# The attention output of a two-block transformer: its projection one slot later, its transposes moved, the fc1 weights buffered per layer

## The chip, the cores and the metric

The kernel runs on one core of one Trainium2 chip. The time is that of the whole program on the device, in microseconds (us), as the median of several runs; before the change it is 182.78 us (three runs, 182.6 to 182.85). A core has five engines, each with its own instruction stream: PE (TensorE, with its weight loads shown apart as PEld), DVE (VectorE), ACT (ScalarE), POOL (GpSimd) and SP (SyncE, which here only starts transfers). The engines meet at semaphores.

## The reference

Two conditioned transformer blocks (DiT) run one after the other on 8 sequences of 128 tokens and 144 channels, 16 heads of 9 channels, an MLP of 576 channels, all in float32:

```python
ada = silu(c) @ W_ada + b_ada                    # six vectors of 144 a sequence
h = modulate(layernorm(x), shift_msa, scale_msa)
q, k, v = split(h @ W_qkv + b_qkv)
o = softmax(q @ k.T / 3) @ v                     # per head
x = x + gate_msa * (o @ W_proj + b_proj)
h = modulate(layernorm(x), shift_mlp, scale_mlp)
x = x + gate_mlp * (gelu(h @ W_fc1 + b_fc1) @ W_fc2 + b_fc2)
```

## The kernel before

It is written by hand in raw instructions: each engine has a program of its own whose order is the order of the code, and every dependence is a semaphore. Tokens lie on the 128 partitions. W_qkv, W_fc1 and the activations that meet them are split into a rounded high part and a low rest, since the products are made of reduced-precision pieces.

The attention of a layer is a software pipeline of **slots** 0 to 9. A slot has pieces of several sequences on each engine. In slot i PE issues, in this order:

- T_k(i+1), T_h, T_q(i+1): transposes of K (L844), of the normed activations (L823) and of Q (L856);
- T_ot(i−2), L957: the attention values of sequence i−2, which came out of PE transposed, are turned back into bank 4;
- pair_x(i), L876 and L867: the scores from which half 0 of sequence i−1 is exponentiated, mixed with the scores from which the maxima of half 1 of sequence i are taken;
- qkv(i+2), L834; T_o(i−2), L963: the normalised output turned once more for the projection;
- pair_y(i): scores of half 1 of sequence i−1 and for the maxima of half 0 of sequence i+1;
- T_q2(i), L928: Q again, with the maxima written into it;
- project(i−2), L971, and last values(i−1), L944.

ACT turns the transposes out of PSUM (HT L445, Q1T L464, Q2T L470, OT L483, oT L489), splits q, k, v (L456, L457), exponentiates the halves (L476, "exp 0" and "exp 1" below) and makes the high parts HS of the activations (L439). DVE evacuates KT (L666), divides by the sums (`normalise`, L689 and L692), takes the negated maxima nm (L672, "nm 1" and "nm 0", of 1024 elements each), writes them into Q (L680, L681), modulates the MLP norms (L609, L619), makes the low parts of Q and K (L657), multiplies the projection by its gate (`gate`, L699) and takes the statistics of a norm (L602, L603). POOL makes the inverse deviations (L363, L364), modulates the attention norms, makes the low parts of HS (L380 to L382), splits weights (`low_weights`, L338 to L349) and adds the gated projection to x (`add_residual`, L386).

A slot also treats the norm of a coming use: sequences 0 to 7 for the attention, and those numbered 8 to 15 are the MLP norms of sequences 0 to 7. Slot 4 treats two (7 and 8), slot 5 the ninth, and so on. `stats(q)` of an MLP norm waits until `add_residual` of sequence q−8 is done (L713); those for the norms of slot i+1 stand last in DVE's slot i.

oT, o and bank 4 exist once. So T_o(n), its evacuation `evac_o(n)` on ACT, `project(n)` and `gate(n)` hand them on, and T_ot of the next sequence waits for the gate (L952). Bank 4 holds the turned values in columns 0 to 255 and the projection behind them. `keep_warm` (L817) are matmuls of 512 columns whose result nobody reads, put where PE would wait; `ada_columns` and `finish_ada` make the modulation vectors of a layer.

The slots −3 to −1 of layer 1 overlap the end of layer 0's MLP; before slot 0 of layer 0 a prologue fills the pipeline.

Of the kernel before, what the change touches and what calls it, by code (L numbers as in the profile page):

```python
# [5 lines left out]
def dit_two_blocks(nc, x, cond_t, w_ada, w_qkv, w_proj, w_fc1, w_fc2, marks, out):  # L6
# [13 lines left out]
    B, T, C = x.shape  # L20
# [27 lines left out]
    with ctx:  # L48
# [21 lines left out]
        w1 = sb("w1", [P, 3, MT * P], F32R)  # L70
# [19 lines left out]
        QK = sb("QK", [P, 3, 2, H * HP], F32R)  # L90
# [19 lines left out]
        ada_bank = [fc1_bank[0], b5]  # L110
# [103 lines left out]
        FIRST_NORMS = 3  # L214

# [8 lines left out]
        def _(sp):  # L224
# [70 lines left out]
            for half in range(2):  # L295
                load_ada(1, half)
            store_ada(0)
            load_mod1(0)
            sp.wait_ge(cleared, 3)
            load_fc1(0)  # L300
            load_proj(0)

            for l in range(L):
# [20 lines left out]
        def _(pool):  # L324
# [7 lines left out]
            def low_weights(l, part, raw, w, n, hi, ready):  # L332

                pieces = [slice(c, min(c + P, n)) for c in range(0, n, P)]
# [11 lines left out]
                else:  # L346
# [3 lines left out]
                    last.then_inc(ready, 1)  # L350
# [37 lines left out]
            def slot(l, i):  # L388
# [37 lines left out]
        def _(act):  # L426
            def high_weights(part, l, raw, w, n, arrived, hi):

                act.wait_ge(arrived, 32 * (l + 1))
                if part == 0:  # L430
                    nc.scalar.copy(split_hi[:, 0:n], raw[:, 1, 0:n]).then_inc(hi, 1)
# [15 lines left out]
            def split_qkv(n):  # L447
# [5 lines left out]
                for k, slot in ((0, 0), (1, D)):  # L453
                    src = b5[:, k * C:(k + 1) * C].rearrange("p (h d) -> p h d", d=D)
                    dst = heads(QK[:, n % 3, k, :])[:, :, slot:slot + 2 * D].rearrange("p h (s d) -> p h s d", d=D)
                    nc.scalar.copy(dst, src.unsqueeze(2).broadcast_to([P, H, 2, D]))  # L456
# [54 lines left out]
            def slot(l, i):  # L511
                q0, n0 = 2 * B * l, B * l
                for q in transposes(i)[0:1]:
# [8 lines left out]
                if i in (1, 2):  # L522
                    high_weights(i - 1, l, raw_1, w1, MT * P, raw_1_in, w1_hi)
# [4 lines left out]
                if 0 <= i - 1 < B:  # L528
# [19 lines left out]
                for q in transposes(i)[1:]:  # L548
                    evac_htm(q0 + q, n0 + q - B)
# [41 lines left out]
        def _(dve):  # L591
# [60 lines left out]

            def low_qk(n):
                dve.wait_ge(split_done, n + 1)
                for k, slot in ((0, 2 * D), (1, 0)):
                    v = heads(QK[:, n % 3, k, :])
                    last = nc.vector.tensor_tensor(v[:, :, slot:slot + D],  # L657
                                                   b5[:, k * C:(k + 1) * C].rearrange("p (h d) -> p h d", d=D),
                                                   v[:, :, D:2 * D].bitcast(F32), ALU.subtract)
                last.then_inc(lo_done, 1)  # L660
# [15 lines left out]
            def split_max(n):  # L676
                v = by_row(QK[:, n % 3, 0, :])
# [6 lines left out]
            def normalise(n):  # L684
# [3 lines left out]
                dve.wait_ge(t4_done, n + 1)  # L688
                link(nc.vector.reciprocal(r, v[:, :, :, D:D + 1]))  # L689
# [30 lines left out]
            def slot(l, i):  # L720
# [3 lines left out]
                if 0 <= i + 1 < B and (l > 0 or i > 0):  # L724
# [466 lines left out]
```

## Time and profile before

| what | before |
|---|---|
| median of three runs | 182.78 us |
| the profiled execution | 182.71 us |
| its span in the trace | 180.9 us |
| PE busy | 161.5 us (89%) |
| PE weight loads | 130.7 us (72%) |
| DVE busy | 119.5 us (66%) |
| ACT busy | 116.0 us (64%) |
| POOL busy | 99.4 us (55%) |

The span runs from the first to the last instruction of the profiled execution; 1.81 us of its time lie outside. Shares are of the span. The DMA engines moved 67 GB/s on average.

### The profile page before, as it was taken

Reading aid. Unit: us, or ns where it says so; the run is one execution under the profiler, and the core shown is the slowest. Engines: PE = TensorE matmul, PEld = TensorE weight load, DVE = VectorE, ACT = ScalarE, POOL = GpSimd, SP = SyncE. Lnnn points to the kernel's source line nnn. Section 1 sums busy time; section 2 is a strip of 40 time slices with the busy share of each in tenths; the row PEclk is TensorE's granted clock in tenths of the full one; section 3 lists DMA queues with packets and bytes.
Section 4 is the critical chain, followed back from the end, with each engine's and each line's share of the span. In section 5 each row is a group of like instructions: output and inputs, shape, how many; then the busy total and the mean of one; then the engine's idle time right before and its main releaser. Section 6 shows DMA issues by size and latency. Waiting matters only on the chain.

```text
span 180.9 us, 5081 instructions
## 1 busy us (share of the span) xinstructions
PE 161.5 (89%) x1830; PEld 130.7 (72%) x1830; DVE 119.5 (66%) x327; ACT 116.0 (64%) x247; POOL 99.4 (55%) x274
## 2 busy tenths in 40 slices
PE   7896879999898999888898989999799999889994
PEld 6465667787686767677686978788587777678993
DVE  6669479899797656435145987989977866334222
ACT  3344578897687675764356676987777667764330
POOL 8654356998935639543776354888944325540000
PEclk9999999999999999999999999999999999999999
DMA  5909731233230005037000002330230000000111
GB/s 137 295 30 244 258 77 32 73 98 97 79 95 4 0 25 182 23 85 222 0 0 4 2 0 76 101 101 26 76 100 4 0 4 0 5 0 16 33 36 49
DMA packets 10134, 12.15 MB, mean 67 GB/s; under 512 B 878, under 2 KB 9718, under 8 KB 10110
## 3 DMA queue, kind: packets, MB, share of 16 engines
q1 hardware_dynamic: 9790, 11.76, 21.6%
q8 instruction: 15, 0.25, 0.5%
q10 hardware_dynamic: 320, 0.07, 0.2%
q14 instruction: 9, 0.07, 0.1%
HBM read 11.01 MB, written 0.81 MB: 65 GB/s over the span
## 4 chain that ended last, share of the span: by engine, by line
PE 51%; POOL 18%; DVE 12%; ACT 8%; issue 7%; DMA 1%; POOLq 0%; DVEq 0%; ACTq 0%
PE bank L1006 8%; PE S L988 8%; PE S L876 6%; PE bank L944 6%; DVE nm L672 5%; PE bank L823 4%; PE bank L817 3%; POOL rstd L364 3%; PE bank L971 3%; POOL w L349 2%; POOL w L345 2%; PE bank L844 2%; PE bank L834 2%; PE bank L928 2%; ACT Pr L476 2%
## 5 line engine op out<-in xcount | busy, mean ns | idle before, releaser
L672 DVE TENSOR_REDUCE nm<-S 128x8 f32<-128x1024 f32 x32 | 38.8, 1219 | 1.8 <-PE S L867 1.3
L476 ACT ACTIVATE Pr<-S 128x1024 f32<-128x1024 f32 x32 | 33.0, 1032 | 3.3 <-PE S L876 3.0
L380 POOL TENSOR_TENSOR HS<-hf,HS 128x128 fp32r<-128x128 f32 x29 | 13.4, 463 | 31.1 <-ACT HS L439 31.1
L876 PE MATMUL S<-Q2T,KT 32*128 32x128 f32 x256 | 21.1, 282 | 3.8 <-DVE nm L672 2.6
L876 PEld LDWEIGHTS S<-Q2T,KT 32*128 32x128 f32 x256 | 16.9, 185 | 9.7 <-ACT Pr L476 6.9
L1006 PE MATMUL bank<-w,GE 128*128 128x144 f32 (+1 forms) x160 | 22.7, 290 | 1.0 <-DVE HS L644 0.9
L988 PE MATMUL S<-HTM,w 128*128 128x512 f32 x80 | 23.1, 414 | 0.1
L1006 PEld LDWEIGHTS bank<-w,GE 128*128 128x128 f32 (+1 forms) x160 | 21.1, 190 | 2.1 <-ACT GE L504 1.3
L867 PE MATMUL S<-KT,Q1T 27*128 27x128 f32 x256 | 19.8, 283 | 0.5 <-ACT Q1T L464 0.5
L364 POOL TENSOR_TENSOR rstd<-veps,mhalf 128x1 f32<-128x1 f32 x32 | 17.6, 550 | 2.7
L944 PE MATMUL bank<-Pr,V 128*32 128x128 f32 x512 | 18.1, 277 | 0.3 <-ACT Pr L476 0.2
L823 PE MATMUL bank<-ident_r,HS 128*128 128x128 f32 x96 | 13.9, 254 | 4.1 <-POOL HS L382 2.1
L834 PE MATMUL bank<-wq,HT 128*128 128x432 f32 x64 | 16.5, 379 | 0.4 <-ACT HT L445 0.2
L867 PEld LDWEIGHTS S<-KT,Q1T 27*128 27x128 f32 x256 | 15.6, 185 | 1.1 <-issue 0.9
L363 POOL TENSOR_SCALAR veps<-mv 128x1 f32<-128x1 f32 x32 | 6.8, 212 | 17.4 <-DVE mv L603 15.6
L504 ACT ACTIVATE GE<-S 128x512 f32<-128x512 f32 (+1 forms) x20 | 11.2, 605 | 7.9 <-PE S L988 7.9
L657 DVE TENSOR_TENSOR QK<-bank,QK 128x144 fp32r<-128x144 f32 x32 | 8.3, 302 | 11.5 <-ACT V L457 11.4
L439 ACT CAST HS<-hf 128x144 fp32r<-128x144 f32 x32 | 10.4, 324 | 8.5 <-DVE hf L619 5.2
L988 PEld LDWEIGHTS S<-HTM,w 128*128 128x128 f32 x80 | 13.8, 188 | 2.5 <-ACT GE L504 0.4
L944 PEld LDWEIGHTS bank<-Pr,V 128*32 128x32 f32 x512 | 12.5, 109 | 3.7 <-ACT Pr L476 1.1
L823 PEld LDWEIGHTS bank<-ident_r,HS 128*128 128x128 f32 x96 | 10.0, 140 | 7.0 <-issue 4.2
L456 ACT CAST QK<-bank 128x288 fp32r<-128x288 f32 x32 | 11.2, 407 | 5.7 <-PE bank L834 5.7
(100 smaller groups left out, 336.4 us busy)
## 6 DMA issues: line engine op xcount, KB each, us to landing
MOD<-ada_scratch SPq DMA_DIRECT2D x12, 432.0 KB, 3.6
MOD<-ada_scratch SPq DMA_DIRECT2D x2, 864.0 KB, 6.8
wada<-in_w_ada SPq DMA_DIRECT2D x4, 216.0 KB, 4.2
raw<-in_w_fc SPq DMA_DIRECT2D x2, 288.0 KB
w<-in_w_fc SPq DMA_DIRECT2D x2, 288.0 KB
out_x<-X SPq DMA_DIRECT2D x8, 72.0 KB, 1.6
raw_q<-in_w_qkv SPq DMA_DIRECT2D x2, 216.0 KB
X<-in_x SPq DMA_DIRECT2D x1, 360.0 KB, 4.6
```

What stands on the lines that cost most here:

```text
L364: nc.gpsimd.tensor_tensor(rstd[:, q % 2:q % 2 + 1], veps[:, q % 2:q % 2 + 1], mhalf[:], ALU.pow).then_inc(rstd_done, 1)
L380: nc.gpsimd.tensor_tensor(hs[:, LO_A:LO_A + P], h[:, 0:P], hs[:, 0:P].bitcast(F32), ALU.subtract)
L456: nc.scalar.copy(dst, src.unsqueeze(2).broadcast_to([P, H, 2, D]))
L476: nc.scalar.activation(Pr[:, half * HALF:(half + 1) * HALF], S2[:], ACT.Exp, scale=SCALE).then_inc(exp_done[half], 1)
L672: nc.vector.tensor_reduce(nm[:, n % 2, half * H // 2:(half + 1) * H // 2], s1_bank(b, half)[:].rearrange("p (h t) -> p h t", t=T), AX.X, A ...
L823: last = nc.tensor.transpose(b5[:, k * T:(k + 1) * T].bitcast(F32R), HS[:, q % 2, k * P:(k + 1) * P], ident_r[:])
L834: last = nc.tensor.matmul(b5[:, 0:3 * C], HT[:, h, :], wq[:, w, :], start=(k == 0), stop=(k == 3))
L867: last = nc.tensor.matmul(s1_bank(b, half)[:, k * BANK + g * T:k * BANK + (g + 1) * T], Q1T[r, n % 2, c], KT[r, n % 3, c], start=True, sto ...
L876: last = nc.tensor.matmul(S2[:, k * BANK + g * T:k * BANK + (g + 1) * T], KT[r, n % 3, c], Q2T[r, c], start=True, stop=True)
L944: last = nc.tensor.matmul(b7[HP * g:HP * (g + 1), half * T:(half + 1) * T], V[:, n % 4, HP * h - ODD * k:HP * (h + 1) - ODD * k], Pr[:, p ...
L988: last = nc.tensor.matmul(fc1_bank[k % 4], w1[:, w, m * P:(m + 1) * P], HTM[:, g, h, :], start=(s == 0), stop=(s == 3))
L1006: last = nc.tensor.matmul(fc2_bank(l, b)[:, 0:C], GE[0:rows, g, m, c:c + T], w2[0:rows, m, :], start=(m == 0), stop=(m == MT - 1))
```

## The change

- On PE pair_x comes ahead of T_ot; the projection goes one slot later, as project(i−3) behind qkv; T_o(i−2) goes to the slot's end. Slot 7 holds what is left over (project(4), T_o(5), project(5)); slots 8 and 9 are as before. T_ot now waits for the evacuation of oT one sequence back, T_o for the gate.
- On ACT `evac_o(i−3)` stands behind the evacuation of Q1T and ahead of exp 0. The copies of q and k become one instruction. The layout of QK is changed for this.
- On DVE `normalise` goes behind nm 1, and `gate(i−3)` ahead of it. The low parts of q and k become one instruction.
- On POOL `add_residual` follows as (i−3).
- w1, the split fc1 weight, has a buffer per layer. Layer 0's is split in the prologue and POOL's slots 1 and 2 (before: POOL's slots 2 to 4, ACT's slots 1 and 2); layer 1's on DVE and ACT in slots −2 and −1 (before: POOL's slots 2 to 4 of layer 1).
- `ada_columns(1)` and `finish_ada(1)` move from slot 7 of layer 0 to the prologue, with the transfers around them; a memset of GE moves from the prologue to POOL's slot 3.
- Slot 0 of layer 0 is written out in the prologue; slot 1 there begins with pair_x. `keep_warm` gets fewer repeats in several places, none in slot 0.
- ACT gets code to evacuate KT, under a condition that is false for every sequence.

```diff
@@ PE, slot @@
+                if 0 < i < B and (l > 0 or i > 1):
+                    pair_x(i, n)
                 if 0 <= i - 2 < B:
                     transpose_ot(l, i - 2, n - 2)
-                if 0 < i < B:
-                    pair_x(i, n)
                 if i == B:
                     fc1(l, 0, 0)
                 if i > 0 and 0 <= i + 2 < B:
                     qkv(l, i + 2, q0 + i + 2, n + 2)
+                if 0 <= i - 3 < B - 3:
+                    project(l, i - 3, n - 3)
                 if B - 2 <= i < B:
                     pe.wait_ge(ht_evac, q0 + i + 4)
-                    keep_warm(b5, 3)
-                if l + 1 < L and i == B - 1:
-                    ada_columns(l + 1)
-                if 0 <= i - 2 < B:
+                    keep_warm(b5, 2)
+                if i in (B, LAST):
                     transpose_o(n - 2)
...
-                if 0 <= i - 2 < B:
+                if i in (B, LAST):
                     project(l, i - 2, n - 2)
+                if i == B - 1:
+                    transpose_o(n - 2)
...
                         values(i - 1, n - 1, half)
+                if 0 <= i - 2 < B - 3:
+                    transpose_o(n - 2)
+                if i == B - 1:
+                    project(l, i - 2, n - 2)
@@ PE, transpose_ot, transpose_o and transpose_q2 @@
                 if b > 0:
-                    pe.wait_ge(mul_done, n)
+                    pe.wait_ge(o_evac, n)
+                    pe.wait_ge(mul_done, n if b >= B - 2 else n - 1)
...
                 pe.wait_ge(norm_done, n + 1)
+                if n > 0:
+                    pe.wait_ge(mul_done, n)
...
-                if b == 0 or b >= B - 2:
-                    keep_warm(b6, 2)
+                if b >= B - 2:
+                    keep_warm(b6, 1)
@@ ACT, slot @@
                     evac_q1(n0 + i + 1)
-                if i in (1, 2):
-                    high_weights(i - 1, l, raw_1, w1, MT * P, raw_1_in, w1_hi)
+                if 0 <= i - 3 < B - 3:
+                    evac_o(n0 + i - 3)
+                if l > 0 and i in (-2, -1):
+                    high_weights(i + 2, l, raw_1, w1[:, l, :, :], MT * P, raw_1_in, w1_hi)
...
-                if l + 1 < L and i == B - 1:
-                    finish_ada(l + 1)
-                if 0 <= i - 2 < B:
+                if i in (B, LAST):
                     evac_o(n0 + i - 2)
@@ DVE, slot and normalise @@
-                if 0 <= i - 2 < B:
+                if i == LAST:
                     normalise(n - 2)
                 if 0 <= i < B and (l > 0 or i > 0):
                     neg_max(i, n, 1)
...
                     split_max(n)
+                if 0 <= i - 3 < B - 3:
+                    gate(n - 3, i - 3)
+                if 0 <= i - 2 < B - 1:
+                    normalise(n - 2)
...
-                if 0 <= i - 2 < B:
+                if i >= B - 1:
                     gate(n - 2, i - 2)
                 for q in norms(i + 1) if i < LAST else [2 * B - 1]:
                     stats(l, q)
+                if l > 0 and i in (-2, -1):
+                    low_weights(l, i + 2)
@@ POOL, slot @@
-                if 2 <= i < 5:
-                    low_weights(l, i - 2, raw_1, w1, MT * P, w1_hi, w1_ready)
+                for q in norms(i):
+                    low_part(q0 + q)
+                if 0 <= i - 3 < B - 3:
+                    add_residual(n - 3, i - 3)
+                if i >= B - 1:
+                    add_residual(n - 2, i - 2)
                 if 6 <= i < 9 and l + 1 < L:
                     low_weights(l + 1, i - 6, raw_q, wq, 3 * C, wq_hi, wq_ready)
-                for q in norms(i):
-                    low_part(q0 + q)
-                if 0 <= i - 2 < B:
-                    add_residual(n - 2, i - 2)
+                if l == 0 and i == 1:
+                    low_weights(0, 2, raw_1, w1[:, 0, :, :], MT * P, w1_hi, w1_ready, 0, 3)
+                if l == 0 and i == 2:
+                    low_weights(0, 2, raw_1, w1[:, 0, :, :], MT * P, w1_hi, w1_ready, 3)
```

**PE, slot 3 of layer 0.** The rows run from the transposes at the slot's start to the values at its end; the four pairs of scores of pair_x and of pair_y read alike, and two rows of each stand for eight. First the order before:

```order
L844 MATMUL bank<-ident_r,QK 128x128 x4
L823 MATMUL bank<-ident_r,HS 128x128 x3
L856 MATMUL bank<-ident_r,QK 128x128 x4
L957 MATMUL bank<-consts,OT 128x4x32 x2
L876 MATMUL S<-Q2T,KT 128x128 x2
...
L834 MATMUL bank<-wq,HT 128x432 x4
L963 MATMUL bank<-consts,o 128x128 x2
L876 MATMUL S<-Q2T,KT 128x128 x2
...
L928 MATMUL bank<-ident_r,QK 128x128 x4
L971 MATMUL bank<-wp,oT 128x144 x2
L944 MATMUL bank<-Pr,V 32x128 x16
```

Then the changed kernel's order in the same slot:

```order
L911 MATMUL bank<-ident_r,QK 128x128 x4
L890 MATMUL bank<-ident_r,HS 128x128 x3
L923 MATMUL bank<-ident_r,QK 128x128 x4
L943 MATMUL S<-Q2T,KT 128x128 x2
...
L1027 MATMUL bank<-consts,OT 128x4x32 x2
L901 MATMUL bank<-wq,HT 128x432 x4
L1043 MATMUL bank<-wp,oT 128x144 x2
L943 MATMUL S<-Q2T,KT 128x128 x2
...
L995 MATMUL bank<-ident_r,QK 128x128 x4
L1011 MATMUL bank<-Pr,V 32x128 x16
L1035 MATMUL bank<-consts,o 128x128 x2
```

The turning back of OT (L957, now L1027) went from ahead of pair_x to behind it, the projection (L971, now L1043) from behind T_q2 to ahead of pair_y, and the turning of o (L963, now L1035) from behind qkv to the slot's last place.

**DVE, the end of slot 4 and the start of slot 5.** nm is a maximum, h1m and hf the modulation of an MLP norm, tmp the gate, bst and mv the statistics of norm 9, rs and o the division by the sums. Before:

```order
L672 TENSOR_REDUCE nm<-S 128x8
L609 SCALAR_TENSOR_TENSOR h1m<-X,mv,MOD 128x144
L619 SCALAR_TENSOR_TENSOR hf<-h1m,rstd,MOD 128x144
L699 TENSOR_TENSOR tmp<-bank,MOD 128x144
L602 BN_STATS bst<-X 128x6
L603 BN_AGGR mv<-bst 128x2
L666 CAST KT<-bank 128x512
L689 RECIPROCAL rs<-bank 128x16
L692 TENSOR_TENSOR o<-bank,rs 128x144
L672 TENSOR_REDUCE nm<-S 128x8
```

In the changed kernel, the same stretch:

```order
L727 TENSOR_REDUCE nm<-S 128x8
L657 SCALAR_TENSOR_TENSOR h1m<-X,mv,MOD 128x144
L667 SCALAR_TENSOR_TENSOR hf<-h1m,rstd,MOD 128x144
L650 BN_STATS bst<-X 128x6
L651 BN_AGGR mv<-bst 128x2
L721 CAST KT<-bank 128x512
L727 TENSOR_REDUCE nm<-S 128x8
L735 CAST QK<-nm 128x4x4
L736 TENSOR_TENSOR QK<-nm,QK 128x4x4
L756 TENSOR_TENSOR tmp<-bank,MOD 128x144
L746 RECIPROCAL rs<-bank 128x16
L749 TENSOR_TENSOR o<-bank,rs 128x144
```

The gate and the division moved behind the first maximum of slot 5; the statistics stay last in slot 4.

**POOL, slot 4, from the modulated norm 7 on.** hf and HS belong to norms 7 and 8, w to the fc1 split; the last row in each is add_residual, of sequence 2 before and of sequence 1 after. Before:

```order
L375 TENSOR_TENSOR hf<-h,MOD 128x144
L349 TENSOR_TENSOR w<-raw,w 128x128 x5
L380 TENSOR_TENSOR HS<-hf,HS 128x128
L381 TENSOR_TENSOR HS<-hf,HS 128x16
L382 CAST HS<-HS 128x16
...
L386 TENSOR_TENSOR X<-X,tmp 128x144
```

In the changed kernel:

```order
L388 TENSOR_TENSOR hf<-h,MOD 128x144
L393 TENSOR_TENSOR HS<-hf,HS 128x128
L394 TENSOR_TENSOR HS<-hf,HS 128x16
L395 CAST HS<-HS 128x16
...
L399 TENSOR_TENSOR X<-X,tmp 128x144
```

The five pieces of the fc1 split are gone from this slot, and the sum onto x behind the two low parts belongs to the sequence before.

## Rows read from the trace of the kernel before

**Rows 1.** Slots 2, 3, 4, 5, 7; 7 of layer 1: us, busy (xcount), PE clock, DMA.

```profile
28.80:34.95 6.15, 5.89 (x95) 4.85 (x92) 5.22 (x13) 5.54 (x12) 4.97 (x15) 1.00 0.25 77
34.95:41.01 6.06, 5.82 (x96) 4.87 (x92) 5.43 (x14) 5.10 (x11) 5.52 (x14) 1.00 0.24 76
41.01:47.36 6.35, 6.03 (x96) 4.80 (x92) 5.99 (x15) 5.18 (x11) 5.73 (x16) 1.00 0.39 121
47.36:54.47 7.11, 6.21 (x99) 5.15 (x95) 5.93 (x16) 5.41 (x12) 3.80 (x14) 1.00 0.20 62
...
61.61:68.38 6.77, 6.66 (x97) 4.71 (x93) 3.60 (x10) 4.73 (x9) 3.53 (x10) 1.00 0.07 20
...
144.29:150.21 5.92, 5.79 (x81) 4.32 (x77) 3.59 (x11) 3.93 (x7) 2.04 (x7) 1.00 0.01 3
```

**Rows 2.** Timeline of PE in slot 3: start, duration, instruction [idle before, releaser].

```profile
35.91 0.41 PE L957 MATMUL bank<-consts,OT 128*128 128x128 f32 x2
36.25 0.33 PE L876 MATMUL S<-Q2T,KT 32*128 32x128 f32 x2
...
36.85 1.05 PE L834 MATMUL bank<-wq,HT 128*128 128x432 f32 x4
37.74 0.39 PE L963 MATMUL bank<-consts,o 128*128 128x128 f32 x2
38.37 0.32 PE L876 MATMUL S<-Q2T,KT 32*128 32x128 f32 x2 [0.24 <-DVE nm L672]
...
39.34 0.72 PE L971 MATMUL bank<-wp,oT 128*128 128x144 f32 x4
39.99 1.08 PE L944 MATMUL bank<-Pr,V 128*32 128x128 f32 x32
```

**Rows 3.** Timeline of ACT in slot 3.

```profile
36.15 0.59 ACT L464 CAST Q1T<-bank 128x512 fp32r<-128x512 f32 x1
36.95 1.03 ACT L476 ACTIVATE Pr<-S 128x1024 f32<-128x1024 f32 x1 [0.21 <-PE S L876]
...
38.69 0.41 ACT L489 COPY oT<-bank 128x256 f32<-128x256 f32 x1
```

**Rows 4.** Timeline of ACT in slot 2.

```profile
30.00 0.59 ACT L464 CAST Q1T<-bank 128x512 fp32r<-128x512 f32 x1
30.48 0.74 ACT L433 CAST w<-raw 128x640 fp32r<-128x640 f32 x1
```

**Rows 5.** Timeline of DVE from the end of slot 4 through slot 5.

```profile
47.49 0.29 DVE L602 BATCH_NORM_STATS2 bst<-X 128x6 f32<-128x144 f32 x1
...
47.93 0.69 DVE L666 CAST KT<-bank 128x512 fp32r<-128x512 f32 x1
49.58 0.26 DVE L689 RECIPROCAL rs<-bank 128x16 f32<-128x16 f32 x1 [0.96 <-PE bank L957]
...
50.22 1.23 DVE L672 TENSOR_REDUCE nm<-S 128x8 f32<-128x1024 f32 x1
...
51.80 0.36 DVE L609 SCALAR_TENSOR_TENSOR h1m<-X,mv,MOD 128x144 f32<-128x144 f32 x1
52.20 0.37 DVE L619 SCALAR_TENSOR_TENSOR hf<-h1m,rstd,MOD 128x144 f32<-128x144 f32 x1
```

**Rows 6.** Timeline of ACT in slot 5, the exponential of half 1.

```profile
52.82 1.02 ACT L476 ACTIVATE Pr<-S 128x1024 f32<-128x1024 f32 x1
```

**Rows 7.** Timeline of POOL: the low part of norm 8 and add_residual.

```profile
48.35 0.46 POOL L380 TENSOR_TENSOR HS<-hf,HS 128x128 fp32r<-128x128 f32 x1
...
49.08 0.50 POOL L386 TENSOR_TENSOR X<-X,tmp 128x144 f32<-128x144 f32 x1
```

**Rows 8.** Timeline of PE: pair_y in slot 1, T_h in slot 5, fillers in slot 0 of layer 1.

```profile
26.32 0.33 PE L876 MATMUL S<-Q2T,KT 32*128 32x128 f32 x2 [0.68 <-ACT Pr L476]
...
48.55 0.42 PE L823 MATMUL bank<-ident_r,HS 128*128 128x128 f32 x3 [0.66 <-POOL HS L382]
...
101.53 0.73 PE L817 MATMUL bank<-warm 128*128 128x512 f32 x2
```

More of the change, by code:

```diff
@@ L330, in link, with low_weights @@
                 pool.wait_ge(pool_step, steps[0])
-            def low_weights(l, part, raw, w, n, hi, ready):
-                pieces = [slice(c, min(c + P, n)) for c in range(0, n, P)]
+            def low_weights(l, part, raw, w, n, hi, ready, first=0, end=None):
+                pieces = [slice(c, min(c + P, n)) for c in range(0, n, P)][first:end]
                 if part == 0:
@@ L452, in split_qkv, with evac_kt @@
                     act.wait_ge(pv_done[1], n - 3)
[L453 to L456, printed above, removed]
+                src = b5[:, 0:2 * C].rearrange("p (k h d) -> p k h d", d=D, k=2)
+                nc.scalar.copy(both(n, 0, D, 2 * D).rearrange("p k h (s d) -> p k h s d", d=D),
+                               src.unsqueeze(3).broadcast_to([P, 2, H, 2, D]))
                 nc.scalar.copy(heads(V[:, n % 4, :])[:, :, 0:D],
                                b5[:, 2 * C:3 * C].rearrange("p (h d) -> p h d", d=D)).then_inc(split_done, 1)
+            def evac_kt(n):
+                act.wait_ge(tk_done, n + 1)
+                if n >= 3:
+                    act.wait_ge(s2_done[1], n - 2)
+                nc.scalar.copy(KT[:, n % 3, :], b6[:]).then_inc(kt_evac, 1)
             def evac_q1(n):
@@ L502, in gelu @@
                     act.wait_ge(fc2_done, GB * (gg - 1))
+                if gg == 0 and m == MT - 1:
+                    act.wait_ge(pool_cleared, 2)
                 rows = P if m < MT - 1 else FR
@@ L651, in low_weights_first, with low_weights @@
                                                in1=raw_q[:, 1, :], op0=ALU.mult, op1=ALU.add).then_inc(wq_rest_ready, 1)
+            def low_weights(l, part):
+                dve.wait_ge(w1_hi, 2 * l + 1 + part)
+                if part == 0:
+                    nc.vector.scalar_tensor_tensor(out=w1[:, l, 2, :], in0=split_hi[:].bitcast(F32), scalar=neg_low[:],
+                                                   in1=raw_1[:, 1, :], op0=ALU.mult, op1=ALU.add)
+                else:
+                    nc.vector.tensor_tensor(w1[:, l, 1, :], raw_1[:, 0, :], w1[:, l, 0, :].bitcast(F32),
+                                            ALU.subtract).then_inc(w1_ready, 1)
             def low_qk(n):
                 dve.wait_ge(split_done, n + 1)
[L655 to L660, printed above, removed]
+                nc.vector.tensor_tensor(both(n, 2 * D, 0, D),
+                                        b5[:, 0:2 * C].rearrange("p (k h d) -> p k h d", d=D, k=2),
+                                        both(n, D, D, D).bitcast(F32), ALU.subtract).then_inc(lo_done, 1)
             def evac_kt(n):
@@ L1033, in slot @@
                 q0, n = 2 * B * l, B * l + i
+                if l == 0 and i == 1:
+                    pair_x(i, n)
                 if 0 <= i + 1 < B:
@@ L1113, in _ @@
             qkv(0, 1, 1, 1)
-            keep_warm(b4, 2)
+            ada_columns(1)
+            keep_warm(b6, 3)
+            transpose_k(0, 1, 1)
+            transpose_q(1, 1)
+            pe.wait_ge(lo_done, 2)
+            transpose_h(2)
+            pe.wait_ge(max_done[1], 1)
+            keep_warm(spare, 2)
+            transpose_q2(0, 0)
+            pair_y(0, 0)
+            qkv(0, 2, 2, 2)
+            pe.wait_ge(ada_ready, L)
+            keep_warm(b4, 3)
             for l in range(L):
-                for i in range(LAST + 1):
+                for i in range(1 if l == 0 else 0, LAST + 1):
                     slot(l, i)
```

96 lines of the change are left out of this document (68 added, 28 removed).

## The prediction

> **What bounds the kernel now.** I read the page's busy shares first: PE is busy for 89% of the span, no other engine for more than 66%. An average hides the stages, so next came the stretches from slot to slot [rows 1]. In slots 2 and 3 PE works 5.89 us of 6.15 and 5.82 of 6.06: a gap of about 0.25. In slot 5 it works 6.21 of 7.11, a gap of 0.90. The granted clock is 1.00 (the 2.4 GHz level) in every row. So in an ordinary slot little is to be won by moving PE's work, and any wait that is put ahead of PE is paid almost in full. PE's timeline says what the gap of slot 3 is: 0.24 us before pair_y, released by DVE's maximum [rows 2]. The gap of slot 5 is mainly 0.66 at T_h, released by POOL's low part [rows 8], which stood behind POOL's weight split. The chain of waits, read last, runs through PE for half of its length, then POOL, DVE and ACT: all four hand on in turn.
>
> **The moved turning of OT (slots 3 and 4, both layers).** I count from the start of slot 3, 34.95. pair_x now comes where T_ot stood, at 35.91, so 0.96; it takes 0.60 (36.25 to 36.85), to 1.56 [rows 2]. T_ot must then wait for oT of the sequence before. ACT turns that out behind Q1T, which started at 36.15, so 1.20 [rows 3]; the next instruction behind a Q1T starts 0.48 after it [rows 4]; the oT copy takes 0.41 [rows 3]. That ends at 2.09, and with 0.04 for the hand-over (from the qkv that follows pair_x to exp 0 it was 0.10, 36.85 to 36.95; I take less, since a copy has no drain of matmuls) 2.13. PE stands still for 0.57.
> From there T_ot 0.34, qkv 0.89 (36.85 to 37.74), project 0.65 (39.34 to 39.99) [rows 2]: pair_y starts at 4.01, where it was 3.42. The wait of 0.24 for the maximum goes, but the new one is longer and stands ahead of it. Exp 1 starts 0.70 after its scores do, as exp 0 did (36.25 to 36.95), at 4.71, and lasts 1.02 [rows 2, 3, 6]: 5.73. Before, the projection lay between T_q2 and the values and covered this; now half 1 of the values waits for it. Add the hand-over, 0.06, half of the values' 1.02 (39.99 to 41.01), and T_o, priced as T_ot, 0.34: 6.64. **Slot 3: +0.58.** Slot 4 was 6.35, because its exp 1 came late already; the same 6.64 makes **+0.29**. Bounds: nothing of the wait is hidden and slot 4 pays as much as slot 3 (+0.58); or oT comes at 1.6 and both gain the old wait (−0.24).
>
> **Slot 5.** Two things act here.
> *The gate and the division behind the first maximum.* project ends at 4.01 by the sum above; then the gate, 0.29, the division 0.64 (49.58 to 50.22), h1m and hf of norm 9, 0.77 (51.80 to 52.57), and high part and exponential, 0.25 behind hf as before (52.57 to 52.82) [rows 5, 6]. The gate is of the shape and price of the statistics' first instruction, 0.29. Exp 1 starts at 6.0 instead of 5.46, ends at 7.0; hand-over, values and T_o add 0.06, 0.51 and 0.34: 7.93, **+0.82**. This bound holds if DVE comes on time.
> *The statistics of norm 9.* They stand last in DVE's slot 4 and need x of sequence 1. Before, add_residual(1) was done in POOL's slot 3; now it is in POOL's slot 4, behind the low part of norm 8, whose hf DVE makes at the end of its own slot 4. With slot 4 ending at 6.64, DVE's last maximum ends near 6.67, hf follows at 7.4 (0.77), the high part on ACT at 7.7, the low part 0.73 (48.35 to 49.08) and add_residual 0.50 [rows 7]: 9.0. The statistics take 0.44 (47.49 to 47.93) [rows 5]: 9.4, which is 2.8 in slot 5. All of that while KT of slot 5 stands queued behind them on DVE; without KT no scores of the next sequence, and behind KT waits nm 1, behind nm 1 pair_y. KT 0.69 to 3.5, nm 1 1.23 to 4.72, its writing into Q 0.35 (51.45 to 51.80), gate 0.29, division 0.64, h1m and hf 0.77, 0.25 to exp 1 [rows 5, 6]: 7.02; exp 1 to 8.04; the same 0.91 behind it to 8.95: +1.84. I take **+1.5**, nearer the upper value, since that chain is of measured pieces, and less than it because T_h of POOL's weight split no longer waits its 0.66 [rows 8] and some of slot 4's figures may come earlier.
>
> **Slots 2, 6 and 7.** Slot 2 loses its projection, 0.65 of PE [rows 2], and the high part of w1 on ACT, 0.74 [rows 4]; the exponential chain sets its end as in slot 3, so between 0 and −0.65: **−0.3**. Slot 6 keeps one of each: 0. Slot 7 gets one projection more, +0.65, loses half of a 0.73 pair of fillers [rows 2, 8], −0.37, and project(5) at its end waits for ACT, which turns oT behind Q2T: 0.48 and 0.41 [rows 3, 4], less the values under them; I take 0.7 (bounds 0 and 0.89): **+1.0** in layer 1. Layer 0's slot 7 loses the modulation columns of layer 1, which are the 0.85 between its 6.77 and layer 1's 5.92 [rows 1]: **+0.15** there.
>
> **Starts.** Pair_y of slot 1 waited 0.68 for an exponential [rows 8]; with pair_x first and slot 0 unrolled that goes: **−0.6** (bounds 0 and −1.0, if the moved modulation columns hide as well). In slot 0 of layer 1 the fillers go, two of together 0.73 [rows 8], and the maximum that they bridged still has to come: **−0.3** (0 to −0.7).
>
> **Costed at nothing.** POOL's splitting of w1 in the prologue and in slots 1 and 2: POOL works 4.97 of 6.15 in slot 2 with the split in it [rows 1]; its nearest row is ACT's piece of 640 elements, 0.74 [rows 4], so three parts wholly uncovered would be 2.2. DVE's two splits of 640 elements in slots −2 and −1, by the 1.23 of a 1024-element pass [rows 5] 0.77 each, stand behind statistics that wait on the MLP; uncovered, 1.5 in all. KT stays on DVE. The copies of q and k on ACT, and their low parts on DVE, are each merged without fewer elements.
> The Trainium skill, Perfetto Trace Analysis, section Optimizing Scalar/DVE Operations, says that grouping operations helps an engine that is saturated, and that an unsaturated one which makes others wait is better served by splitting them. No row here is of a merged copy; slot 3's 5.43 busy of 6.06 on DVE is no saturation [rows 1]. By its figures a merged pair saves an estimated 0.05 on ACT and 0.12 on DVE a slot, 0.8 to 1.9 us over 16 slots if one or the other lay on the path, and the sum would be 186.3 to 185.2.
>
> **Sum.** Layer 0: −0.6 −0.3 +0.58 +0.29 +1.5 +0.15 = +1.62. Layer 1, whose slots I price alike: −0.3 −0.3 +0.58 +0.29 +1.5 +1.0 = +2.77. Together +4.39 on the profiled execution's own 182.71 (180.9 of span and 1.81 around it): **187.1 us**. The median of the runs shown, 182.78, is 0.07 above it, nothing in this.
>
> **Rivals.**
> *Faster: the waits are covered.* If oT is copied by 1.8 of a slot rather than 2.09, T_ot waits no longer than pair_y did, and if the statistics come before KT is due, POOL's relief decides. Then slots 3 and 4 lose 0.24 four times, slot 5 its 0.66 twice: −0.96 −1.32, with the starts −0.9, slots 2 −0.6 and slots 7 +1.15: **180.1 us**. For it: the wait of slot 5 stood behind the weight split that POOL's slot 4 loses, and ACT has 5.10 of 6.06 to do in slot 3, so it has room to be early [rows 1]. Against: the copy stands behind Q1T in the code, and Q1T cannot start before T_q ends. 0.18.
> *Slower, without the statistics' wait.* Slot 5 costs 0.82 twice instead of 1.5: **185.8 us**, 0.20. It decides if add_residual(1) ends before DVE's hf pair does, that is if POOL finds HS earlier than 7.7.
> *Nothing to see.* Gains of starts and POOL equal the losses: **182.8 us**, 0.05.
> *The clock falls.* Fillers go and PE gets waits of 0.57 a slot. In rows 1 slot 5 had 0.90 of gaps and stayed at 1.00, so I give it 0.03; one slot at the 1.2 GHz level would add up to its 5.8 of PE's work: beyond **190 us**.
> The Trainium skill, TensorE: Matmul & The Clock Gate, section A second HAM failure mode, tells of short idle stretches between groups of matmuls that make the clock fall and rise. No run here shows a row at the lower level.
> *The forecast*, with both waits: 0.54.
>
> **From this to the numbers.** A change of 0.2%, 0.37 us, is about what a measurement of this kernel can tell from none. Faster 0.18, same 0.05, slower 0.77. For 8 in 10 the range takes the slower cases and the near half of the faster one: 181.0 to 189.2; the forecast's own, from slot 5's 0.82 and 1.84 and slot 7's 0 and 0.89, is 185.0 to 188.2.
>
> **What would show it.** Right: in slots 3 and 4 PE idle ahead of L1027, released by the oT copy of L521, 0.5 to 0.6 us; slots of 6.6; in slot 5 DVE idle ahead of the statistics, released by POOL's add_residual, and PE idle for KT or nm behind it; PE idle ahead of the last project in slot 7. Wrong: no wait at L1027, or statistics that end before the T_k of slot 5; then the time falls towards 180. A granted clock below 1.00 would make all of it moot.

## The result and the profile after

The changed kernel takes **187.68 us** (four runs, 187.58 to 187.92), the kernel before 182.78 (three runs, 182.60 to 182.85): a ratio of 1.027 with a 95% interval of 1.025 to 1.029. It is slower by 4.9 us; 187.1 was forecast. Here and below, an execution more than 1.5% longer than the fastest of the same kernel is left out of medians and ranges. The profiled execution took 187.58, its span is 185.8. Against the span before that is +4.9, and the time lies in a few places. The page's first line and its row of the clock:

```profile
span 185.8 us, 5058 instructions
...
PEclk9999999999969999999999999999999999999999
```

One digit of the clock is no 9. The stretches of the slots, with the columns of [rows 1], are slots 2, 3, 4, 5, 7 and 8 of layer 0, then 0, 5 and 7 of layer 1:

```profile
27.63:33.34 5.71, 5.32 (x91) 4.25 (x88) 4.70 (x10) 4.84 (x10) 4.64 (x13) 1.00 0.31 82
33.34:39.69 6.35, 5.84 (x94) 4.86 (x93) 5.49 (x13) 5.11 (x11) 4.27 (x11) 1.00 0.26 72
39.69:46.03 6.34, 5.83 (x93) 4.85 (x92) 5.41 (x14) 5.12 (x11) 4.33 (x12) 1.00 0.37 121
46.03:55.47 9.44, 7.23 (x96) 6.02 (x96) 6.43 (x17) 5.86 (x13) 3.92 (x12) 0.87 0.15 47
62.76:69.54 6.78, 5.72 (x80) 4.30 (x80) 3.03 (x9) 4.80 (x10) 2.87 (x9) 1.00 0.13 43
69.54:76.58 7.04, 6.08 (x71) 4.46 (x69) 3.61 (x13) 3.43 (x6) 5.83 (x17) 1.00 0.00 0
99.22:106.40 7.18, 6.25 (x63) 5.69 (x64) 6.05 (x12) 4.68 (x10) 4.38 (x12) 1.00 0.02 3
132.67:141.22 8.55, 6.34 (x96) 5.19 (x96) 6.41 (x17) 5.75 (x13) 3.19 (x10) 1.00 0.20 55
148.19:154.95 6.76, 5.69 (x80) 4.29 (x80) 3.04 (x9) 4.36 (x9) 1.97 (x6) 1.00 0.01 2
```

[rows 1] has most of the same stretches before; those of slot 8 of layer 0 and of slots 0 and 5 of layer 1 were:

```profile
68.38:74.09 5.71, 5.71 (x72) 4.53 (x68) 3.00 (x9) 3.71 (x7) 5.29 (x15) 1.00 0.45 155
96.86:103.60 6.74, 6.69 (x65) 6.05 (x66) 5.70 (x12) 4.66 (x11) 3.66 (x12) 1.00 0.01 4
130.02:137.15 7.13, 6.21 (x99) 5.15 (x95) 5.92 (x17) 5.41 (x12) 3.79 (x14) 1.00 0.21 65
```

Slot 5 grew by 2.33 us in layer 0 (7.11 before) and by 1.42 in layer 1 (7.13). Slot 3 grew by 0.29, slot 4 by nothing, slot 7 of layer 1 by 0.84; slot 2 shrank by 0.44. Two losses had not been priced: slot 8 of layer 0, 5.71 before, grew by 1.33, and slot 0 of layer 1, 6.74 before, by 0.44. The start gained: slot 2 begins at 27.63, before at 28.80.

**Slot 3, the moved turning of OT.** PE's timeline, then ACT's:

```profile
35.52 0.41 PE L1027 MATMUL bank<-consts,OT 128*128 128x128 f32 x2 [0.44 <-issue]
35.68 1.04 PE L901 MATMUL bank<-wq,HT 128*128 128x432 f32 x4
36.56 0.65 PE L1043 MATMUL bank<-wp,oT 128*128 128x144 f32 x4
37.14 0.33 PE L943 MATMUL S<-Q2T,KT 32*128 32x128 f32 x2
```

```profile
34.55 0.59 ACT L496 CAST Q1T<-bank 128x512 fp32r<-128x512 f32 x1
35.03 0.39 ACT L521 COPY oT<-bank 128x256 f32<-128x256 f32 x1
...
37.84 1.02 ACT L508 ACTIVATE Pr<-S 128x1024 f32<-128x1024 f32 x1
```

Q1T starts 1.21 into the slot, oT ends at 2.08, T_ot starts at 2.18: as worked out, 1.20, 2.09 and 2.13. The trace puts PE's 0.44 down to "issue"; the copy that ends 0.10 earlier is what it needs, as ot_copy_first below shows. What follows was shorter than priced: from T_ot to pair_y 1.62 instead of 1.88. T_ot starts 0.16 ahead of qkv here; the 0.34 of the forecast was its distance to pair_x, which followed it before.

**Slots 4 and 5, the statistics of norm 9.** DVE, POOL and PE:

```profile
46.21 0.37 DVE L667 SCALAR_TENSOR_TENSOR hf<-h1m,rstd,MOD 128x144 f32<-128x144 f32 x1
48.26 0.31 DVE L650 BATCH_NORM_STATS2 bst<-X 128x6 f32<-128x144 f32 x1 [1.68 <-POOL X L399]
...
48.71 0.67 DVE L721 CAST KT<-bank 128x512 fp32r<-128x512 f32 x1
49.30 1.21 DVE L727 TENSOR_REDUCE nm<-S 128x8 f32<-128x1024 f32 x1
```

```profile
47.01 0.46 POOL L393 TENSOR_TENSOR HS<-hf,HS 128x128 fp32r<-128x128 f32 x1 [1.95 <-ACT HS L466]
...
47.74 0.49 POOL L399 TENSOR_TENSOR X<-X,tmp 128x144 f32<-128x144 f32 x1
```

```profile
50.66 0.32 PE L943 MATMUL S<-Q2T,KT 32*128 32x128 f32 x2 [0.76 <-DVE nm L727]
52.78 0.55 PE L890 MATMUL bank<-ident_r,HS 128*128 128x128 f32 x3 [1.00 <-DVE QK L713]
53.27 1.94 PE L1011 MATMUL bank<-Pr,V 128*32 128x128 f32 x32
...
139.78 1.32 PE L1011 MATMUL bank<-Pr,V 128*32 128x128 f32 x32
```

This is the forecast chain: DVE idles 1.68 us for POOL's add_residual, which stands behind the low part of norm 8, and that waited for the norm's high part; KT, the maxima, PE's pair_y (0.76) and the slot's second T_h (1.00) follow late. The values then take 1.94; in slot 5 of layer 1, the last row, they take 1.32. Stretches of one microsecond in layer 0 show why: the clock was granted at half, the 1.2 GHz level.

```profile
51.00:52.00 1.00, 0.79 (x16) 0.57 (x12) 0.93 (x5) 0.00 (x0) 0.00 (x0) 1.00 0.84 270
53.00:54.00 1.00, 1.00 (x19) 0.84 (x22) 0.86 (x1) 1.00 (x3) 1.00 (x4) 0.50 0.00 0
55.00:56.00 1.00, 1.00 (x10) 0.87 (x6) 0.00 (x0) 0.37 (x1) 0.49 (x1) 0.50 0.00 0
57.00:58.00 1.00, 0.56 (x17) 0.45 (x18) 0.42 (x2) 1.00 (x4) 0.00 (x0) 1.00 0.00 0
```

Layer 1's slot 5 has the same waits (0.75 and 0.98) and a clock of 1.00. The difference of the two, 9.44 − 8.55 = 0.9 us, is about what the low level cost there; a little more lies at the start of slot 6.

**The two places not priced.** In slot 8 of layer 0, POOL now does its split of the next qkv weight behind add_residual, so ahead of the deviations of norms 12 and 13 instead of behind them; PE's values wait for an exponential that is queued on ACT behind the high part of norm 13. POOL, then PE:

```profile
70.67 1.61 POOL L357 TENSOR_TENSOR wq<-raw_q,split_lo 128x128 fp32r<-128x128 f32 x4
...
72.63 0.55 POOL L377 TENSOR_TENSOR rstd<-veps,mhalf 128x1 f32<-128x1 f32 x1
```

```profile
76.00 0.64 PE L1011 MATMUL bank<-Pr,V 128*32 128x128 f32 x16 [0.96 <-ACT Pr L508]
```

In slot 0 of layer 1, one of DVE's splits and a small cast of POOL start together, and the cast takes four times as long:

```profile
99.56 0.81 POOL L395 CAST HS<-HS 128x16 fp32r<-128x16 f32 x1
```

```profile
99.52 0.79 DVE L708 TENSOR_TENSOR w<-raw,w 128x640 fp32r<-128x640 f32 x1
```

```profile
100.51 0.42 PE L890 MATMUL bank<-ident_r,HS 128*128 128x128 f32 x3 [0.75 <-POOL HS L395]
```

**Slot 7.** Forecast was a wait of PE ahead of the slot's last project, for ACT's copy of oT. In layer 1 the trace has no idle time there; PE waits earlier, ahead of the second half of the values, for exp 1:

```profile
153.70 0.64 PE L1011 MATMUL bank<-Pr,V 128*32 128x128 f32 x16 [0.67 <-ACT Pr L508]
154.45 0.76 PE L1043 MATMUL bank<-wp,oT 128*128 128x144 f32 x4
```

### The profile page after: what moved, and what is told of

It reads as the page before. It is cut to its first block, busy times and chain, and to the rows that moved or that the text cites. A ratio compares the mean times of both kernels' runs of the same rounds, so it can differ in the third digit from the quotient of the medians.

```text
span 185.8 us, 5058 instructions
## 1 busy us (share of the span) xinstructions
PE 161.0 (87%) x1823; PEld 130.0 (70%) x1823; DVE 117.2 (63%) x313; ACT 115.4 (62%) x231; POOL 94.7 (51%) x259
## 4 chain that ended last, share of the span: by engine, by line
PE 51%; DVE 20%; issue 11%; POOL 8%; ACT 7%; DVEq 1%; POOLq 0%; ACTq 0%
PE bank L1078 7%; DVE nm L727 7%; PE S L1060 7%; PE bank L1011 6%; PE S L943 5%; PE bank L901 5%; ACT Pr L508 4%; PE bank L890 4%; PE bank L1043 3%; PE S L884 3%; PE bank L911 2%; PE bank L1035 2%; PE bank L923 2%; DVE hf L667 2%; POOL rstd L377 2%
## 5 line engine op out<-in xcount | busy, mean ns | idle before, releaser
L1011 PE MATMUL bank<-Pr,V 128*32 128x128 f32 x512 | 20.8, 287 | 4.7 <-ACT Pr L508 4.3
L376 POOL TENSOR_SCALAR veps<-mv 128x1 f32<-128x1 f32 x32 | 7.3, 227 | 19.4 <-DVE mv L651 18.0
L481 ACT CAST QK<-bank 128x576 fp32r<-128x576 f32 x16 | 10.6, 662 | 7.4 <-PE bank L901 7.1
L650 DVE BATCH_NORM_STATS2 bst<-X 128x6 f32<-128x144 f32 x32 | 9.7, 304 | 8.5 <-POOL X L399 8.4
```

Source lines behind the costliest of these rows:

```text
L1011: last = nc.tensor.matmul(b7[HP * g:HP * (g + 1), half * T:(half + 1) * T], V[:, n % 4, HP * h - ODD * k:HP * (h + 1) - ODD * k], Pr[:, p ...
```

## The experiments

Times are medians; slots are read from each run's profile. Runs of the kernel before beside them lay between 181.6 and 184.9, so differences under a microsecond are read from the slots and not from the medians.

**One cause at a time.** The residual on POOL:

```diff
-                for q in norms(i):
+                for k, q in enumerate(norms(i)):
+                    if k == 1 and 0 <= i - 3 < B - 3:
+                        add_residual(n - 3, i - 3)
                     low_part(q0 + q)
-                if 0 <= i - 3 < B - 3:
+                if 0 <= i - 3 < B - 3 and len(norms(i)) == 1:
                     add_residual(n - 3, i - 3)
```

> The changed kernel with one edit on POOL: where a slot has two norms (slot 4), add_residual stands between their two low parts and no longer behind both. Theory (the statistics of norm 9, last in DVE's slot 4, wait for that residual, and KT and the maxima of slot 5 queue behind them): DVE's wait of 1.68 us ahead of the statistics goes; slot 5 of layer 1 falls from 8.55 to about 7.9, that of layer 0 from 9.44 to about 7.9 since the clock has no long wait to fall in; about 2.1 us faster than the changed kernel, 185.6. Rival (slot 5 is set by gate and division behind the first maximum): slot 5 stays within 0.3 and the time within 0.5 of 187.7.

185.05 us (184.40 to 185.57). The stretches of slot 5 in the two layers:

```profile
46.72:54.20 7.48, 6.15 (x96) 5.16 (x96) 6.38 (x17) 5.62 (x13) 2.74 (x9) 1.00 0.22 59
131.05:138.68 7.63, 6.27 (x97) 5.16 (x96) 6.51 (x17) 5.76 (x13) 2.75 (x9) 1.00 0.22 61
```

The statistics follow hf without a wait (47.18, behind 46.90), slot 5 falls by 1.96 and 0.92, and the clock of layer 0 stays at 1.00. This wait was most of slot 5's loss; +0.37 and +0.50 of it remain. The clock of the whole run was 1.00 in three of the four runs and 0.99 in one; the changed kernel had 0.99 in all four.

The oT copy on ACT:

```diff
+                if 0 <= i - 3 < B - 3:
+                    evac_o(n0 + i - 3)
                 for q in transposes(i)[0:1]:
...
                     evac_q1(n0 + i + 1)
-                if 0 <= i - 3 < B - 3:
-                    evac_o(n0 + i - 3)
```

> The changed kernel with one edit on ACT: the copy of oT of the sequence before stands first in the slot, no longer behind HT and Q1T. Theory (T_ot's wait of 0.45 us in slots 3 to 6 is for this copy and is on the path): the wait goes, slots 3, 4 and 6 fall by 0.3 to 0.45 in both layers, in all 2 to 3 us: 185.2. Rival (the wait returns at the next place, ahead of pair_y for the maximum or ahead of the values for exp 1): slots 3 and 4 within 0.1 of 6.35, 187.5. Other rival: HT and Q1T come 0.4 later and PE pays that: slower than 187.7.

186.57 us (three runs, 186.50 to 187.52; the profiled execution itself took 189.84). Its slots 3 and 4 of layer 0, where the clock was 1.00, and PE in slot 4:

```profile
33.35:39.22 5.87, 5.79 (x94) 4.86 (x93) 5.10 (x12) 5.23 (x11) 4.27 (x11) 1.00 0.24 78
39.22:45.71 6.49, 5.78 (x94) 4.85 (x92) 5.92 (x16) 5.23 (x11) 4.31 (x12) 1.00 0.39 118
```

```profile
44.94 0.65 PE L1011 MATMUL bank<-Pr,V 128*32 128x128 f32 x16 [0.71 <-ACT Pr L508]
```

Each theory holds in a slot: slot 3 shrinks by 0.48 and is now shorter than before the change (5.87 to 6.06), while in slot 4 the wait returns as 0.71 us ahead of the values, for exp 1. In layer 1 it returns as 0.44, and slot 4 shrinks by 0.11. The wait for oT is real, but ending it alone was worth about 1 us where 2 to 3 were expected.

The splits:

```diff
@@ POOL, slot @@
                         modulate(q0 + q, l, q)
+                if 6 <= i < 9 and l + 1 < L:
+                    low_weights(l + 1, i - 6, raw_q, wq, 3 * C, wq_hi, wq_ready)
...
-                if 6 <= i < 9 and l + 1 < L:
-                    low_weights(l + 1, i - 6, raw_q, wq, 3 * C, wq_hi, wq_ready)
@@ DVE, slot @@
-                if l > 0 and i in (-2, -1):
-                    low_weights(l, i + 2)
+                if l > 0 and i in (6, 7):
+                    low_weights(l, i - 6)
```

> The changed kernel with two edits at places far apart. POOL's splits of the next layer's qkv weight (slots 6 to 8 of layer 0) stand ahead of the low parts again, as before; DVE's two splits of the fc1 weight move from slots -2 and -1 of layer 1 to its slots 6 and 7. Theory: in slot 8 of layer 0 values wait 0.96 us for an exponential that stands behind the high part of norm 13, whose deviation POOL makes only after a split of 1.6; with the split ahead slot 8 falls from 7.04 to about 5.7. In slot 0 of layer 1 the wait of 0.75 at T_h is for a POOL cast that took 0.81 instead of 0.20 while DVE split the weight; it falls to 0.2 or less. Together 1.7 to 2.0 faster: 185.8. Rival (project(5) at the end of slot 7 makes slot 8 late; POOL's cast is slow by itself): under 0.5 faster.

190.46 us (188.83 to 190.62): slower, although both places came out as the theory had it. Slot 8 of layer 0 took 5.87 (from 7.04), slot 0 of layer 1 6.54 (from 7.18), and POOL's cast was 0.20 again:

```profile
98.72 0.20 POOL L395 CAST HS<-HS 128x16 fp32r<-128x16 f32 x1
```

What went wrong was my new place: the second split, last in DVE's slot 7 of layer 1, stands behind statistics that wait for the slot's last projection. DVE reaches it at 155.11, when PE is already in slot 8 (from 153.47), and fc1 of slot 8 waits for it.

```profile
156.00 1.72 PE L1060 MATMUL S<-HTM,w 128*128 128x512 f32 x4 [1.11 <-issue]
```

Behind that wait the clock was at the lower level (0.50 from 158 to 162 us) and slot 8 of layer 1 took 10.16 instead of 5.87. So the second split went to slot 6 alone:

```diff
-                if l > 0 and i in (-2, -1):
-                    low_weights(l, i + 2)
+                if l > 0 and i in (-2, 6):
+                    low_weights(l, 0 if i < 0 else 1)
```

> The changed kernel with DVE's second fc1 split of layer 1 moved from slot -1 to the end of slot 6 as its only edit. Theory (POOL's cast of 0.81 us beside that split is what T_h waits 0.75 for): the cast is 0.20 again, the wait is gone, slot 0 of layer 1 falls from 7.18 to about 6.5, and slots 6 to 8 of layer 1 stay as they were: 187.0. Rival (the split costs as much in slot 6): 187.7.

188.61 us, 186.53 to 189.29, clock 0.97 to 1.00. Slot 0 of layer 1 took 6.54, and slots 6 to 8 of that layer 6.95, 6.76 and 5.87, as forecast. But slots 6 and 7 of layer 0, which the edit does not touch, took 7.82 and 8.72 with a clock as low as 0.55: in this execution the low level came not only in slot 5 (8.93) but there as well. The median says nothing of the edit; the slot does.

The order on DVE:

```diff
+                for q in split_norms(i)[0] if i < B else []:
+                    if q >= B:
+                        scale_mlp(q0 + q, l, q - B)
+                        shift_mlp(q0 + q, l, q - B)
                 if 0 <= i - 3 < B - 3:
                     gate(n - 3, i - 3)
                 if 0 <= i - 2 < B - 1:
                     normalise(n - 2)
-                for q in split_norms(i)[0]:
+                for q in split_norms(i)[0] if i >= B else []:
```

> The changed kernel with the modulation of the MLP norm ahead of gate and division as its only edit. Theory (the late hf holds exp 1 in slots 5 to 7 whatever else waits): slots 6 and 7 lose 0.4 to 0.7 each in both layers, slot 5 0.5 and in layer 0 perhaps the fall of the clock: 2 to 3.5 us, 184.5 to 185.5. Rival (it helps only where the other waits are gone, and the statistics' wait still sets slot 5): under 1 us, 187.

184.85 us (184.11 to 186.07). Slots 6 and 7 of layer 1 fell from 6.97 and 6.76 to 6.25 and 6.12; the waits ahead of the values, 0.76 and 0.67, are gone. Slot 5 stayed long (9.50 and 8.31): there the statistics decide. Right on slots 6 and 7, wrong on slot 5.

**Fillers against the clock.** In slot 5, PE:

```diff
+                if i == 5:
+                    pe.wait_ge(kt_evac, n + 2)
+                    keep_warm(b6, 2)
                 if 0 <= i <= B:
                     pair_y(i, n)
```

> The changed kernel with two matmuls of 512 columns whose result nobody reads, in slot 5 of each layer where PE waits 0.75 us for the maximum ahead of pair_y. Theory (layer 0's slot 5 is 0.9 longer than layer 1's only since the clock fell to the 1.2 GHz level after these waits): layer 0's slot 5 falls from 9.44 to 8.5 with the clock at 1.00, layer 1's stays at 8.55; 186.8. Rival (the fillers end late and push pair_y back, or the clock falls all the same behind the wait of 1.00 at T_h): 187.5 or more.

187.67 us. The fillers covered the wait they were put in (0.76 to 0.28), and the clock fell all the same behind the wait of 0.98 at T_h: slot 5 of layer 0 took 9.29. From that T_h on:

```profile
52.11:57.00 4.89, 4.16 (x52) 3.63 (x52) 2.99 (x6) 2.83 (x6) 1.96 (x6) 0.65 0.02 6
```

The rival holds. Taking the cause of the waits away (the residual) kept the clock in that profile, though a wait of 0.89 at this T_h was left; covering one of them did not. Fillers in both waits were not tried.

**The order and the rest apart.** All of the attention's order as before, all else as in the change; the core of the edit:

```diff
-                if 0 <= i - 3 < B - 3:
-                    project(l, i - 3, n - 3)
...
+                if 0 <= i - 2 < B:
+                    project(l, i - 2, n - 2)
@@ POOL @@
-                if 0 <= i - 3 < B - 3:
-                    add_residual(n - 3, i - 3)
-                if i >= B - 1:
+                if 0 <= i - 2 < B:
                     add_residual(n - 2, i - 2)
```

> The changed kernel with the attention's order of before on PE, ACT and DVE and with add_residual(i-2) on POOL (project behind T_q2, turning of OT ahead of pair_x, division ahead of the first maximum), but with the new prologue, the fc1 buffers, the merged copies and the fillers of the changed kernel. Theory (the new order costs, the prologue and the moved splits gain): start -1.2, slot 5 without T_h's wait for POOL -0.5 in each layer, slots 3 and 4 as before, against +1.0 to +1.7 from the splits of the middle: 181.5 to 182.5. Rival (the order is not what costs): above 185.

180.49 us (179.55 to 180.60), 0.989 of the kernel before (0.983 to 0.995), a microsecond below what was expected. Its slot 5 in both layers, and slot 0 of layer 1:

```profile
46.74:53.04 6.30, 6.05 (x98) 5.08 (x94) 5.58 (x13) 5.34 (x11) 2.85 (x10) 1.00 0.22 70
94.23:102.75 8.52, 7.76 (x63) 7.13 (x64) 6.40 (x12) 4.70 (x10) 4.37 (x12) 0.80 0.01 3
128.88:135.17 6.29, 6.05 (x98) 5.08 (x94) 5.93 (x16) 5.36 (x11) 2.84 (x10) 1.00 0.25 74
```

So the new order as written costs 7.2 us (187.68 to 180.49), the low clock that came with it included, and all the rest of the change together gains 2.3. Slot 5 without POOL's weight split is 0.81 and 0.84 shorter than before, more than the 0.66 at T_h; but slot 4 of layer 0 is 0.37 longer (6.72), so that the two slots gain 0.44 in layer 0 and 1.03 in layer 1. Slot 0 of layer 1 kept its wait of 0.75 and had a low clock. The late split removes both:

> The kernel with the attention's order of before and the new prologue and buffers, with DVE's second split of layer 1's fc1 weight (640 elements, 0.79 us) moved from slot -1 to the end of slot 6 of layer 1. Theory (in slot -1 it lengthens a POOL cast from 0.20 to 0.81 us and so PE's T_h by 0.75, and behind that wait the clock was seen at the 1.2 GHz level): slot 0 of layer 1 falls from 8.52 to about 6.6, 1.5 to 2 us faster than 180.49: 178.5 to 179. Rival (the cast and the clock have other causes): slot 0 stays above 8 and the time at 180.5.

178.55 us (178.30 to 179.01); slot 0 of layer 1:

```profile
94.18:100.73 6.55, 6.24 (x63) 5.70 (x64) 5.43 (x11) 4.67 (x10) 3.75 (x12) 1.00 0.01 4
```

**The new order mended.** Residual, oT copy and POOL's split of the diffs above together; then hf first as well; then the late split as well:

> The changed kernel with three edits together: add_residual between the low parts in slot 4, the oT copy first on ACT, POOL's split of the next qkv weight ahead of the low parts. Theory (three causes that add up, shown so far as 2.6, 0.5 to 0.7 and, in the trace, 1.2): 183.0 to 183.6, slots 3 at 5.9, slot 5 at 7.2 to 7.6, slot 8 of layer 0 at 5.9. Rival (each only uncovers the next wait, exp 1 behind the late high part above all): 184.5 or more.

183.08 us (181.94 to 184.49), slots 3 at 5.86, slot 8 of layer 0 at 5.87, slot 5 of layer 0 at 6.99: the theory's sum held. Layer 1's later slots in this profile had a clock down to 0.64 and are not read.

> The same three edits and one more on DVE: in slots up to 7 the modulation of the MLP norm (h1m, hf) stands ahead of gate and division, which in the change stand between the first maximum and it. Theory (in slots 5 to 7 exp 1 waits on ACT for the high part of a norm that waits for gate and division, and these for the projection behind qkv): hf comes 0.8 earlier, waits ahead of the values for exp 1 (0.66 to 0.76 in slots 6 and 7 of the changed kernel) shrink by half or more, 1 to 2 us less than with the three edits: 181.5 to 182.5. Rival (T_o at the slot's end then waits for the division, which is now later): no gain over the three edits.

179.68 us (178.54 to 180.37): 3.4 less, where 1 to 2 were expected. Slots 5 to 7 of layer 0 fell from 6.99, 6.98 and 6.80 to 6.88, 6.26 and 6.22, in all 1.4; part of the rest may be the clock, which was below 1.00 in most runs with three edits, and at 1.00 in this profile.

> The new attention order with all five edits: residual between the low parts, oT copy first, POOL's split ahead of the low parts, hf ahead of gate and division, and DVE's second fc1 split moved to slot 6 of layer 1. Theory (the five are independent places; the last takes the 0.76 us wait at T_h in slot 0 of layer 1 away): 0.6 to 0.8 less than the four, 178.9 to 179.1, within 0.5 of the old order with the same late split (178.55). Rival (the split in slot 6 delays the maximum of slot 7, which the new order does not cover): 179.7 or more.

**178.01 us** (177.41 to 178.53), 0.969 of the kernel before (0.962 to 0.977): faster than both kernels, and 1.7 below the four edits where 0.6 to 0.8 was expected. Against the old order with the late split it is 0.5 less, and the runs overlap. In the two profiles the mended order is shorter in slots 2, 3 and 6 of both layers, by 0.19 to 0.66 each, and longer in slots 5 and 7, by 0.22 to 0.60 each: in the end the new order itself gained hardly anything. Slots 3 and 5 of layer 0:

```profile
33.52:39.38 5.86, 5.78 (x94) 4.85 (x93) 5.12 (x12) 5.21 (x11) 4.27 (x11) 1.00 0.30 78
45.90:52.77 6.87, 6.03 (x96) 5.22 (x96) 6.04 (x16) 5.74 (x13) 2.76 (x9) 1.00 0.20 64
```

## Why the prediction was right, and where its terms were off

The direction, the size and the chief mechanism were right: the time came out 0.6 us above the forecast, inside its own range. Several terms were off, and one had the wrong mechanism.

- **The statistics of norm 9** wait for add_residual behind norm 8's low part: forecast to free DVE for KT 2.8 into slot 5, measured 2.68 (48.71 − 46.03). Layer 1's +1.42 met the +1.5. Layer 0's +2.33 did not: the clock, a rival on which I put 0.03 and up to 5.8 us, added 0.9. It did not take the place of the forecast mechanism but came on top of it. In pool_residual_first the wait is gone and slot 5 has neither.
- **The wait of T_ot**: 0.57 forecast, 0.44 measured, and the pieces behind it 0.26 shorter. So slot 3 lost 0.29 and not 0.58, slot 4 nothing instead of 0.29. Mis-sized, by adding up distances between starts from the old order, where another instruction followed: pair_x behind T_ot (0.34; 0.16 to qkv), the values behind project (0.65; 0.58 to pair_y).
- **Slot 7**: +0.01 and +0.84 against +0.15 and +1.0, near in size by luck. The 0.7 for the last project did not come; PE waited 0.67 for exp 1, which stood behind hf, and hf behind the gate and the division. With hf first that wait is gone and slot 7 of layer 1 takes 6.12, 0.20 above before. I had priced this delay in slot 5 only.
- **Slot 6** was priced at nothing: −0.17 in layer 1, +0.15 in layer 0, where the low clock still held at its start (0.94 over the slot). That too is partly luck: in layer 1 two waits of 0.41 and 0.34 went, and two of 0.45 and 0.76 came.
- **Slot 2**: −0.44 and −0.42 against −0.3.
- **Start**: −1.17 by slot 2 against −0.6, the lower bound of the range being −1.0.
- **Costed at nothing, wrongly**: the slots behind 7. I moved POOL's qkv split past add_residual without asking what POOL does next; the deviation of norm 13 came late, +1.33. And DVE's fc1 splits were covered on DVE but not on POOL: slot 0 of layer 1 lost 0.44 where −0.3 was forecast. Their removal, with nothing else there changed, gives 5.87 and 6.54.

By these terms the forecast's errors were +1.3 (slot 8), +0.8 (layer 0's slot 5) and +0.7 (slot 0 of layer 1) on one side, about −0.6 (start), −0.3 (slots 2), −0.3 (slots 7) and −1.2 (slots 3 and 4) on the other: the closeness of the total is partly luck. Two sums were slips: slot 5 at 0.82 twice gives 185.7 and not 185.8, and the lower end of the forecast's own range, 185.0, takes slot 7's 0 in one layer only (in both it is 184.3).

The merged copies saved little: the two copies of q and k on ACT, together 0.70 in slot 3 before, are one of 0.64 to 0.68 now, and DVE's two low parts, 0.52 together, are one of 0.45. In old_attention_order, which has them in the old order, slot 3 of layer 1 took 6.04, before 6.05: there they lay on no path. The estimate from the figures of the Trainium skill's page Perfetto Trace Analysis, section Optimizing Scalar/DVE Operations, 0.05 on ACT and 0.12 on DVE, agrees with the trace on ACT; on DVE the trace has 0.07, and that decides.

Open: why the low level comes in layer 0's slot 5 and not in layer 1's behind the same waits, and in another execution, of the same instructions up to there, in slots 6 and 7 as well. No run isolates it.

## What to carry to other kernels

A reordering is priced by what stands behind each moved instruction on its own engine: here a residual, a copy, two weight splits and the place of two DVE instructions cost 9.7 us together (187.68 to 178.01). Where a small change of order loses time, look for the instruction that the next engine waits for and move that, before undoing the order; covering one of two waits with fillers did not help. Price the order apart from what came with it, too: mended, the new order was level with the old one with the same rest (178.01 and 178.55), and the gain over the kernel before came from the rest, the late split included.

## What the runs showed of the hardware

A POOL cast of 16 columns that starts beside a DVE tensor_tensor on 640 float32 elements, both in SBUF, took 0.81 us instead of 0.20, and was 0.20 when that split was moved. Beside the moved split, last in DVE's slot 6 of layer 1 in late_split_alone, a POOL instruction on one column took 0.67 instead of 0.19; slots 6 and 7 kept their lengths. The Trainium skill's page Perfetto Trace Analysis, section Optimizing Scalar/DVE Operations, says that GpSimd and DVE share a read port of SBUF; that fits, and no run here tells the port from another cause.

The granted clock of PE fell to 0.50 behind waits of 0.76 and 1.00 us in slot 5 of layer 0, and stayed at 1.00 behind waits of 0.75 and 0.98 in layer 1. It was at half from 53 to 56 us and full again by 57; PE worked without a pause in between. With fillers the waits were 0.28 and 0.98, and it fell all the same; in pool_residual_first one of 0.89 was left, and it stayed at 1.00.
